# The last two rows of A y one by one in both halves of the TensorE array, with the last block loaded by halves

## What was changed

Rows 10 and 11 are no longer a group. Their blocks of columns 12 to 15 come one row after the other: each block alone uses both halves of the array, its four tiles in turn, so that the row's sum lies in two parts, one in each half of the bank, and the transposed bank holds both. The last block of all is loaded as two halves, each with its own semaphore. Each of the two rows has its own finish, on 256 elements where a group has 512, except for the products with y and their sum, which run over both parts. In all finishes the sum of h for the mean is no longer taken from h: the sum of `total` is taken before the wait for the transposes, and -0.01 * 64 * outer is added to it.

```diff
+ALONE = 10, 11
...
+@dataclass
+class Finish:
+    rows: tuple
+    done: int = 0
+    sums: Sums = None
...
-    p.closing += [lone_pair(4), pair(6, 14), pair(6, 15)] + [pair(5, c) for c in range(12, nb)]
-    for k, b in enumerate(p.closing):
-        for one, _ in b.halves:
-            p.done_at[one.r // 2] = k
+    p.closing += [lone_pair(4), pair(6, 14), pair(6, 15)]
+    p.closing += [Block(r, c, "plain") for r in ALONE for c in range(12, nb)]
+    p.closing[-1].by_halves = True
+    p.finishes = [Finish((2 * j, 2 * j + 1)) for j in range(nb // 2) if 2 * j not in ALONE] + [Finish((r,)) for r in ALONE]
+    for f in p.finishes:
+        f.done = max(k for k, b in enumerate(p.closing)
+                     if {one.r for one, _ in b.halves} & set(f.rows))
+    p.finishes.sort(key=lambda f: f.done)
...
+        kept_sum = sb("kept_sum", [P, 2, tiles])
...
+        def finish_bank(f):
+            return {ALONE[0]: acc[:, 1], ALONE[1]: spare[:, 1]}[f.rows[0]] if len(f.rows) == 1 else group_bank(f.rows[0] // 2)
...
-                    sp.dma_start(a_ring[:, b.slot, :], a_blocks[b.r, b.c].rearrange("p t i -> p (t i)")
-                                 ).then_inc(s_slot[b.slot], 16)
-            sp.wait_ge(s_out, 16 * len(p.groups))
+                    for k, landed in enumerate((s_part, s_slot[b.slot]) if b.by_halves else (s_slot[b.slot],)):
+                        at = slice(k * half, tiles) if not b.by_halves else slice(k * half, (k + 1) * half)
+                        sp.dma_start(a_ring[:, b.slot, at.start * wide:at.stop * wide],
+                                     a_blocks[b.r, b.c, :, at].rearrange("p t i -> p (t i)")).then_inc(landed, 16)
+            sp.wait_ge(s_out, 16 * len(p.finishes))
...
-            def finish_group(n, j):
-                deviation(nb + n, 2)
+            def finish(n, f):
+                deviation(nb + n, len(f.rows))
                 act.wait_ge(s_result, n + 1)
-                act.dma_start(out[2 * j:2 * j + 2].rearrange("r p t f -> p r t f"), total[:, 2 * j:2 * j + 2]
-                              ).then_inc(s_out, 16)
+                rows = slice(f.rows[0], f.rows[-1] + 1)
+                act.dma_start(out[rows].rearrange("r p t f -> p r t f"), total[:, rows]).then_inc(s_out, 16)
...
-            for n, j in enumerate(finish_order):
-                if n >= len(finish_order) - 2:
-                    finish_group(n - 1, finish_order[n - 1])
-                gather_bank(p.groups[j], p.closing[p.done_at[j]].number + 1, group_bank(j))
-                if 0 < n < len(finish_order) - 2:
-                    finish_group(n - 1, finish_order[n - 1])
-            finish_group(len(finish_order) - 1, finish_order[-1])
+            count = len(p.finishes)
+            for n, f in enumerate(p.finishes):
+                if n >= count - 2:
+                    finish(n - 1, p.finishes[n - 1])
+                gather_bank(f.sums, p.closing[f.done].number + 1, finish_bank(f))
+                if 0 < n < count - 2:
+                    finish(n - 1, p.finishes[n - 1])
+            finish(count - 1, p.finishes[-1])
...
+                    if t == 0 and b.by_halves:
+                        pe.wait_ge(s_part, 16)
+                    if t == (half if b.by_halves else 0):
+                        pe.wait_ge(s_slot[b.slot], b.landed)
...
+            def multiply_alone(b):
+                once(s_y, "y", b.c + 1)
+                bank = finish_bank(Finish((b.r,)))
+                first, high_first = ("alone", b.r) not in started, ("alone", b.r) not in started and b.r not in started
+                started.add(("alone", b.r))
+                multiply_plain(raw[:, b.c], b, bank[low], bank[high], first, high_first).then_inc(s_plain, 1)
...
-                for j in finish_order:
-                    if p.done_at[j] + 2 == k:
-                        turn_group(j)
+                for f in p.finishes:
+                    if f.done + 2 == k:
+                        turn_sums(f)
+                if b.kind == "plain":
+                    multiply_alone(b)
+                    continue
...
-            def normalise(n, rows, to, plain=None, carried=None):
+            def normalise(n, rows, to, plain=None, carried=None, sums=None):
                 part = h[:, 0:rows]
-                nc.vector.tensor_reduce(out=stat[:, 0, 0:rows], in_=part, op=ALU.add, axis=AX_X)
-                dve.drain()
-                nc.vector.scalar_tensor_tensor(out=part, in0=stat[:, 0, 0:rows].unsqueeze(3).broadcast_to(
+                if sums is None:
+                    sums = stat[:, 0, 0:rows]
+                    nc.vector.tensor_reduce(out=sums, in_=part, op=ALU.add, axis=AX_X)
+                    dve.drain()
+                nc.vector.scalar_tensor_tensor(out=part, in0=sums.unsqueeze(3).broadcast_to(
...
-            def result(n, j):
-                pair_of, outer = slice(2 * j, 2 * j + 2), stat[:, 0]
-                turn = p.groups[j].turn
-                dve.wait_ge(s_turned, turn + 1)
-                for r in (2 * j, 2 * j + 1):
-                    by_row = turned[:, p.banks[turn][0], :, half_of(r) * feat:(half_of(r) + 1) * feat]
-                    last = nc.vector.tensor_tensor(sq[:, r % 2], raw[:, r], by_row, ALU.mult)
+            def result(n, f):
+                rows, count = slice(f.rows[0], f.rows[-1] + 1), len(f.rows)
+                outer, sums = stat[:, 0, 0:count], kept_sum[:, 0:count]
+                source = turned[:, p.banks[f.sums.turn][0]]
+                dve.wait_ge(s_kept, nb)
+                nc.vector.tensor_reduce(out=sums, in_=total[:, rows], op=ALU.add, axis=AX_X)
+                dve.wait_ge(s_turned, f.sums.turn + 1)
+                if count == 2:
+                    for r in f.rows:
+                        by_row = source[:, :, half_of(r) * feat:(half_of(r) + 1) * feat]
+                        last = nc.vector.tensor_tensor(sq[:, r % 2], raw[:, r], by_row, ALU.mult)
+                    products = sq[:]
+                else:
+                    both = sq[:].rearrange("p r t f -> p (r t f)")
+                    last = nc.vector.tensor_tensor(both.rearrange("p (t s f) -> p t s f", t=tiles, s=2),
+                                                   raw[:, f.rows[0]].unsqueeze(2).broadcast_to([P, tiles, 2, feat]),
+                                                   source.rearrange("p t (s f) -> p t s f", s=2), ALU.mult)
+                    products = both.rearrange("p (r t e) -> p r t e", r=1, t=tiles)
                 last.then_inc(s_taken, 1)
                 dve.drain()
-                nc.vector.tensor_reduce(out=outer, in_=sq[:], op=ALU.add, axis=AX_X)
+                nc.vector.tensor_reduce(out=outer, in_=products, op=ALU.add, axis=AX_X)
                 dve.drain()
-                nc.vector.tensor_tensor(outer, outer, dots[:, pair_of], ALU.add)
+                nc.vector.tensor_tensor(outer, outer, dots[:, rows], ALU.add)
                 dve.drain()
-                dve.wait_ge(s_kept, nb)
-                nc.vector.scalar_tensor_tensor(out=h[:], in0=outer.unsqueeze(3).broadcast_to([P, 2, tiles, feat]),
-                                               scalar=-R_CONST, in1=total[:, pair_of], op0=ALU.mult, op1=ALU.add)
+                nc.vector.scalar_tensor_tensor(out=sums, in0=outer, scalar=-R_CONST * feat, in1=sums, op0=ALU.mult,
+                                               op1=ALU.add)
+                nc.vector.scalar_tensor_tensor(out=h[:, 0:count], in0=outer.unsqueeze(3).broadcast_to(
+                    [P, count, tiles, feat]), scalar=-R_CONST, in1=total[:, rows], op0=ALU.mult, op1=ALU.add)
                 dve.drain()
-                normalise(nb + n, 2, total[:, pair_of]).then_inc(s_result, 1)
+                normalise(nb + n, count, total[:, rows], sums=sums).then_inc(s_result, 1)
```

## The program it belongs to

```python
def cheb(x, L, w, bias):                 # L = adj, 8192 x 8192 f32; x 8192 x 64
    T_prev, T_curr = x, L @ x
    out = x @ w[0] + T_curr @ w[1]
    for k in (2, 3):
        T_next = 2.0 * (L @ T_curr) - T_prev
        out = out + T_next @ w[k]
        T_prev, T_curr = T_curr, T_next
    return out + bias

y = layernorm(x + cheb(x, adj, weights, bias))          # eps 1e-5
Ay = adj @ y
outer = 0.01 * sum(y * Ay, axis=1, keepdims=True)
out = layernorm(y + 1.0 - 0.1 * y - outer)
```

## Where the time went without the edit

| what | value |
|---|---|
| time, median of 3 (lowest to highest) | 1685.05 us (1684.26 to 1685.75) |
| the profiled execution's own time | 1685.26 us |
| its span | 1683.5 us |
| PE busy, share of the span | 1628.1 us, 97% |
| DVE busy | 1063.2 us, 63% |
| ACT busy | 822.2 us, 49% |
| HBM read | 664.96 MB, 396 GB/s over the span |
| stores of the result | 8 of 256 KB |

### Its profile

One profiled execution on the slowest core, in us unless ns is written; L12 is line 12 of the kernel. 1 busy time (PEld: TensorE's weight loads), 2 busy tenths in 40 slices (PEclk: granted clock), 3 DMA queues, 4 the chain that ended last, 5 costly groups with the idle time before them and its releaser, 6 DMA issues.

```text
span 1683.5 us, 18459 instructions
## 1 busy us (share of the span) xinstructions
PE 1628.1 (97%) x7368; PEld 1038.9 (62%) x7368; DVE 1063.2 (63%) x1124; ACT 822.2 (49%) x877; POOL 110.0 (7%) x133
## 2 busy tenths in 40 slices
PE   9999889999999999999999999999999999999885
PEld 5444445556667777688888886556566666577332
DVE  1122334455678888788989886867656676567155
ACT  1112223344566676677777774444444555456010
POOL 0100000000011111000000000201100000000000
PEclk9999999999999999999999999999999999999999
DMA  9999999999999999799999996999999999999996
GB/s 387 420 422 421 421 422 420 421 421 420 422 421 421 416 415 358 290 361 377 372 383 364 390 374 262 378 406 415 401 421 421 421 421 421 421 420 421 421 421 264
DMA packets 93862, 668.27 MB, mean 397 GB/s; under 512 B 10449, under 2 KB 12625, under 8 KB 12625
## 3 DMA queue, kind: packets, MB, share of 16 engines
q1 hardware_dynamic: 91456, 664.97, 96.7%
q10 hardware_dynamic: 2320, 2.13, 0.4%
HBM read 664.96 MB, written 2.10 MB: 396 GB/s over the span
## 4 chain that ended last, share of the span: by engine, by line
PE 84%; DMA 10%; DVE 3%; ACT 1%; issue 1%; DVEq 0%; SPq 0%; ACTq 0%
PE acc L705 19%; PE acc L707 18%; PE acc L709 18%; PE acc L717 12%; DMA a_ring<-a_blocks 10%; PE spare L730 6%; PE side L730 2%; PE side L717 2%; PE spare L821 2%; DVE a_low L897 2%; PE turned L776 1%; PE turned L730 1%; ACT a_high L520 1%; PE acc L730 1%; PE spare L717 0%
## 5 line engine op out<-in xcount | busy, mean ns | idle before, releaser
L897 DVE TENSOR_TENSOR a_low<-a_ring,a_high 128x1024 fp32r<-128x1024 f32 x718 | 873.9, 1245 | 284.2 <-ACT a_high L520 266.9
L520 ACT ACTIVATE a_high<-a_ring 128x1024 fp32r<-128x1024 f32 x718 | 745.5, 1057 | 393.8 <-DMA a_ring<-a_blocks 197.6
L705 PE MATMUL acc<-a_high,operand 128*128 128x512 f32 x1436 | 571.7, 398 | 14.5 <-DVE a_low L897 14.2
L707 PE MATMUL acc<-a_low,operand 128*128 128x512 f32 x1436 | 561.7, 391 | 0.0
L709 PE MATMUL acc<-a_high,operand 128*128 128x512 f32 x1436 | 561.4, 391 | 0.0
L705 PEld LDWEIGHTS acc<-a_high,operand 128*128 128x128 f32 x1436 | 270.7, 188 | 107.0 <-DVE a_low L897 34.1
L717 PE MATMUL acc<-a_ring,raw 128*64 128x512 f32 x656 | 305.8, 601 | 4.0 <-DMA a_ring<-a_blocks 4.0
L709 PEld LDWEIGHTS acc<-a_high,operand 128*128 128x128 f32 x1436 | 270.5, 188 | 58.0
L717 PE MATMUL side<-a_ring,raw 128*64 128x512 f32 x656 | 305.8, 602 | 0.0
L707 PEld LDWEIGHTS acc<-a_low,operand 128*128 128x128 f32 x1436 | 270.7, 189 | 53.1
L717 PEld LDWEIGHTS acc<-a_ring,raw 128*64 128x64 f32 x656 | 83.5, 137 | 151.1 <-issue 135.6
(11 more groups left out here) (73 smaller groups left out, 597.6 us busy)
## 6 DMA issues: line engine op xcount, KB each, us to landing
a_ring<-a_blocks SPq DMA_DIRECT2D x632, 1024.0 KB, 15.2
a_ring<-x_halves SPq DMA_DIRECT2D x2, 1024.0 KB, 10.6
out<-total ACTq DMA_DIRECT2D x8, 256.0 KB, 9.5
sq<-weights SPq DMA_DIRECT2D x2, 64.0 KB, 2.9
bias_all<-bias ACTq DMA_DIRECT2D x1, 32.0 KB, 2.9
```

The source lines that it names most:

```text
L520: act.activation(a_high[:, n % HALVES, :], a_ring[:, b.slot, part], ACT.Copy).then_inc(s_high, 1)
L705: nc.tensor.matmul(acc[:, place, :], rounded, a_high[:, n % HALVES, part], start=first and t == 0, stop=False, skip_group_check=True)
L707: nc.tensor.matmul(acc[:, place, :], rounded, a_low[:, n % HALVES, part], start=False, stop=False, skip_group_check=True)
L897: nc.vector.tensor_tensor(a_low[:, n % HALVES, :], a_ring[:, b.slot, part], a_high[:, n % HALVES, :], ALU.subtract).then_inc(s_low, 1)
```

## Measured

About level: a run takes 0.27% less time than it did.

| | before | after |
|---|---|---|
| time, median of 12 runs each (lowest to highest) | 1684.57 us (1683.21 to 1685.75) | 1679.74 us (1678.36 to 1682.30) |
| profiled execution: its time, its span | 1685.26, 1683.5 us | 1681.16, 1679.4 us |
| PE busy | 1628.1 us | 1629.4 us |
| DVE busy | 1063.2 us | 1067.1 us |
| stores of the result | 8 of 256 KB | 7 of 256 KB, 2 of 128 KB |

The ratio of the times is 0.9973, with a 95% interval of 0.9966 to 0.9980: 4.5 us faster, between 3.4 and 5.7 (the two medians differ by 4.8 us). All engines have as much to do as before or more (DVE 3.9 us more); only the order and the shape of the last work changed.

A forecast was written before the change was run, and what follows sets the result against it. The kernel's end, behind the last landing of A, was taken as the bound. TensorE's 2.75 us and the shorter last finish gave 4.8 us, cut to 4.1 by row 10: 1680.9 us, 8 in 10 between 1679.2 and 1682.7.

The forecast's parts named there:

- TensorE, said to lose 2.75 us: Behind the last landing: a half block is a quarter of the last pair's 3.67 us, so 2.75 us go.
- The last finish, said to shrink from 6.95 to 4.9 us: VectorE, first product to store issue: sum taken ahead, five operations on 256 elements instead of 512; 6.95 to 4.9 us.
- The store, left out of the sum: From the last store's issue to the end: the prediction listed no saving here.
- The landing not to move: Last load of A, at 1668.78: same bytes in the same queue, so expected to land at the same time.
- The row before is just in the way: Row 10 ahead of row 11 at the end: holds it up, so 4.1 us are saved, not 4.8.
- The queue of finishes: VectorE, with a ninth finish: rows 12 and 13 end at 1663.1, row 10 at 1669.9, row 11 runs 1671.9 to 1676.8.
- The rival: VectorE: sum update and ninth finish cost more than gained, row 10 two to three us later, 1683.5 us; slower 0.02.

The follow-up runs named there:

- second profile: The changed kernel, unaltered, timed and traced once more as the base for the follow-ups: 1680.02 us, ratio 0.9975 to the kernel before.

## Looking back

### Why the prediction was right, and where its steps were off

The kernel became 4.5 us faster (3.4 to 5.7), 1679.74 us; forecast were 4.1 us and 1680.9, "faster" with 0.68. The main cause is that less work stands behind the landing of the last load: 14.7 us from that landing to the end before, 9.5 us after. By part:

- **TensorE, said to lose 2.75 us: 2.66 us.** From the landing to the copy of the last bank it took 3.83 us, now 1.17. With the last block of the changed kernel loaded in one piece it took 2.03 us: so 0.86 us are the split load, and 1.80 us are that only one block, not a pair of two, is left when the last data arrive.
- **The last finish, said to shrink from 6.95 to 4.9 us: 4.85 us.** With one norm and one store for rows 10 and 11 together it took 6.22 us, and the kernel 1.7 us more. With the sum taken ahead as the only change to the kernel before, it took 6.27 us. So about 0.7 us are the sum, and 1.4 us the shorter operations of a finish for one row. The Trainium skill, VectorE: DVE Perf Modes, section "The TRN2 errata — SBUF-src ops pay a fixed extra latency per instruction", gives an f32 tensor_tensor of N elements as (N + 151) / 0.96 ns: 691 ns at 512 and, as an estimate from it, 424 ns at 256. The trace agrees: 0.69 us before, 0.42 to 0.43 us after.
- **The store, left out of the sum: 0.46 us.** From its issue to the end 2.59 us for 256 KB, 2.13 us for 128 KB. This is the term that was missing; with it the parts behind the landing make 5.2 us.
- **"The landing not to move": it came 0.4 us later in the profile, counted from the same point of the program (a copy on ScalarE that both kernels make some 68 us ahead of it), and 0.8 us later in the changed kernel's second profile.** This step failed; it takes back part of the 5.2 us. Both kernels load the same bytes, and with the last block in one piece the landing was as late (68.60 us after that point against 68.53 with two halves), so the split is not what moved it. Nor was that load issued later: it went out 45.6 us after that point, in the kernel before 45.7, and took 23.04 us to land instead of 22.08. What made it slower isn't shown.
- **"The row before is just in the way", said to cost 0.7 us: beside the later landing it cost nothing that shows.** This step failed in its size. The queue of finishes itself was sized well: counted from that same point, row 10's norm ended at 68.7 us (forecast 68.9) and row 11's first product came at 70.6 (forecast 70.9), and the period of the queue is 6.93 us, against 7.02 before. But the landing came later than assumed and took the place that the row before was to have. In the first profile ScalarE was free of row 10 0.1 us before it copied row 11, and TensorE, which came to the last blocks behind row 10's transposes, lost only 0.1 us to the landing; in the second profile both had 0.5 us to spare. With row 10's norm left out, but its copy and transposes kept, the copy of row 11 still started 1.17 us behind the landing, and the ratio to the kernel before stayed 0.9975. In that kernel the landing was later still (68.8 us), so it doesn't tell what row 10 costs with an early one. An estimate from the first profile does: with the landing at 67.74 as before, the copy could have started at 68.9 us, and row 10 would have held it to 69.2, so 0.3 us and not 0.7. With the mean taken from h again, which lengthens every finish, the row before did come last: the copy's releaser was the end of row 10, 0.5 us behind TensorE, and the kernel was 1.7 us slower than the changed one.

So the total came out close in part by luck: the store's 0.46 us and a row that was hardly in the way stood against the later landing. By the profiles the end moved 4.8 us in the first and 4.4 us in the second.

The rival, that the ninth finish and the update of the sum would make VectorE two to three microseconds late, is refuted. The update costs 0.08 us from its start to the next operation's (1674.20 to 1674.28), and leaving the sum out of the finish gives more than that. Counted from the common point, the finish of rows 12 and 13 ends at 62.0 us instead of 64.9, and row 10's products start at 63.9.

### What to carry to other kernels

Where a kernel ends on a stream of loads, the end is worth what work is left behind the last landing: arrange the last pieces so that the last load completes the smallest unit that can be finished alone, and move everything that doesn't need it (here a sum) ahead of the wait. Splitting the last unit also puts its predecessor right in front of it, so look at that queue too: here it had 0.1 us to spare in one profile and 0.5 us in another, and one more reduction per finish used it up. Once several waits end together like this, shortening one of them alone gains no more than the distance to the next. A gain ahead of a wait that isn't last is worth nothing by itself: the same sum, alone on the kernel before, gained 0.7 us of the last finish and nothing in the seven before it.

### What was not expected of the hardware

The landing of the last load is not where the full rate would put it. DMA of the kernel before, in the two microseconds up to its last landing at 1668.78 (packets, MB, then the queues' shares of the 16 engines' time; q1 is the loads, q10 the stores):

```profile
DMA packets 294, 0.46 MB, mean 232 GB/s; under 512 B 23, under 2 KB 268, under 8 KB 268
...
q10 hardware_dynamic: 259, 0.25, 35.6%
q1 hardware_dynamic: 35, 0.21, 25.4%
```

And between 1656.78 and 1660.78:

```profile
DMA packets 333, 1.69 MB, mean 423 GB/s; under 512 B 39, under 2 KB 139, under 8 KB 139
```

The same view of the changed kernel's second run, 1667.68 to 1669.68, its landing:

```profile
DMA packets 138, 0.19 MB, mean 97 GB/s; under 512 B 18, under 2 KB 115, under 8 KB 138
...
q10 hardware_dynamic: 107, 0.10, 14.2%
q1 hardware_dynamic: 31, 0.09, 11.7%
```

The rate falls from 423 to 232 and 97 GB/s while the last loads are still under way. The engines aren't full by then, 61% of their time in the kernel before and 26% in the changed one, and the stores take more of it than the loads. The Trainium skill, DMA: Bandwidth & Descriptors, section "Issuing engines are not separate DMA queues", says that DMAs of different issuing engines run on the same 16 engines and interleave; these rows agree. In the kernels with rows 10 and 11 alone the store of rows 12 and 13 is issued 6.0 to 6.9 us before the last landing, in the kernel before 2.8 us, and the landing comes at 68.1 to 68.8 against 67.7 us. But the kernel before with only the sum issued that store 4.5 us ahead and landed at 67.6, so that this store delays the landing stays a guess. All these landings are counted from the common point of the program. The kernel without row 10's norm fits it too: there a second store went out 6.4 us ahead of the landing, which is the latest, 68.8.
